# Tempered cross-attention and the last expert stage in one loop of 86 slots

## The diff under test

One loop of 86 slots holds both stages. Beside slot t's cross-attention, a tile of four sequences whose cross-attention is done goes through normalisation, routing and the four experts, spread over nine slots (OPENED to CLOSED); its pieces stand at eight or nine fixed points, `experts(t, n)`, between the pieces of the cross-attention on each engine. The gate works on four sequences (GRP = 4) instead of eight. The scores keep four PSUM banks; the other four are one for small products, one for the network and the output (ps_o), one shared by all hidden values, transposes and routing of the experts (ps_h), and one for their results (ps_d). `use` numbers the fills of ps_h in the order in which TensorE makes them. The weights' products run before the loop. Means and reciprocal roots of the normalisations go to GpSimd, with pow instead of ScalarE's square root. The functions mixed_experts, route, hidden_expert and normed_expert are gone.

```diff
-    GRP = 8
-    RING = 13
+    GRP = 4
+    RING = GRP + 5
...
-        ps_f, ps_h1, ps_h2, ps_t = ps_z[0:3, 0:N], ps_z[0:H, N:2 * N], ps_z[0:H, 2 * N:3 * N], ps_z[:, 3 * N:4 * N]
+        ps_m, ps_o, ps_h, ps_d = ps("ps_m"), ps("ps_o"), ps("ps_h"), ps("ps_d")
+        ps_x, ps_q, ps_k, ps_v = ps_m[:, 0:P], ps_m[:, P:2 * P], ps_m[:, 2 * P:2 * P + K], ps_m[0:K, 3 * P:4 * P]
+        ps_oT, ps_y = ps_x, ps_q
+        ps_f, ps_h1, ps_h2, ps_t = (ps_o[0:rows, 0:N] for rows in (3, H, H, P))
+        bank = ps_h[:, :].rearrange("p (i t) -> p i t", i=T)
+        down = ps_d[:, :].rearrange("p (i d) -> p i d", i=T)
...
+        OPEN = LAST + T + 1
+        SLOTS = 4 * (TILES - 1) + OPEN + 8
...
+        OPENED, GATED, TURNED, MIXED, SECOND, TURNED2, CLOSED = (OPEN + n for n in (0, 1, 2, 3, 4, 6, 7))
+
+        def uses_of(t):
+
+            order = []
+            if (j := tile(t, SECOND)) is not None:
+                order += [("pre1", j, 0)]
+            if (j := tile(t, OPENED)) is not None:
+                order += [("turn", j, 0), ("pre0", j, 0), ("router", j, 0)]
+            if (j := tile(t, GATED)) is not None:
+                order += [(k, j, n) for n in range(4) for k in ("gate", "up")][:7]
+            if (j := tile(t, TURNED)) is not None:
+                order += [("up", j, 3), ("T0", j, 0)]
+            if (j := tile(t, TURNED2)) is not None:
+                order += [("T1", j, 0)]
+            if (j := tile(t, TURNED)) is not None:
+                order += [("relu", j, n) for n in range(2)]
+            if (j := tile(t, MIXED)) is not None:
+                order += [("me", j, n) for n in range(2)] + [("ml", j, n) for n in range(4)]
+            return order
+
+        use = {u: n for n, u in enumerate(u for t in range(SLOTS) for u in uses_of(t))}
...
         @block.tensor
         def _(pe):
...
+            def fill(kind, j, n=0):
+
+                wait(pe, emptied, use[kind, j, n])
+
+            def holds(kind, j, n=0):
+
+                pe.wait_ge(emptied, use[kind, j, n] + 1)
+
+            def product(name, n):
+                w_hi, w_lo = c.f1_parts[name]
+                nc.tensor.matmul(ps_h[:, :], w_hi[:, n, :], m_hi[:, :, :], start=True, stop=False)
+                nc.tensor.matmul(ps_h[:, :], w_hi[:, n, :], m_lo[:, :, :], start=False, stop=False)
+                nc.tensor.matmul(ps_h[:, :], w_lo[:, n, :], m_hi[:, :, :], start=False, stop=True).then_inc(filled, 1)
...
+            def hidden(kind, j, n, name):
+                fill(kind, j, n)
+                product(name, n)
+
+            def downs(expert, j, units, w2, some):
+                if some[0] == 0:
+                    holds(*{"a": ("up", j, 3), "b": ("me", j, 1), "d": ("ml", j, 3)}[expert])
+                    wait(pe, down_done, result[expert, j])
+                for i in some:
+                    for n, unit in enumerate(units):
+                        ins = nc.tensor.matmul(ps_d[:, i * P:i * P + P], hid[unit][:, i, :], w2[:, n, :],
+                                               start=n == 0, stop=n == len(units) - 1)
+                if some[-1] == T - 1:
+                    ins.then_inc(down_ps, 1)
+
+            def turned(k, j):
+                pe.wait_ge(rows_ready, rows[k, j] + 1)
+                fill(f"T{k}", j)
+                for i in range(T):
+                    ins = nc.tensor.transpose(ps_h[:, i * P:i * P + P], full[k][:, i, :], c.ident[:, :])
+                ins.then_inc(filled, 1)
...
+            def experts(t, n):
+
+                first, gate, middle, mixed = tile(t, OPENED), tile(t, GATED), tile(t, TURNED), tile(t, MIXED)
+                second, rest, last, closed = tile(t, SECOND), tile(t, SECOND + 1), tile(t, TURNED2), tile(t, CLOSED)
...
+                if n == 1 and first is not None:
+                    pe.wait_ge(xm_ready, first + 1)
+                    fill("turn", first)
+                    for i in range(T):
+                        ins = nc.tensor.transpose(ps_h[:, i * P:i * P + P], xm[:, i, :], c.ident[:, :])
+                    ins.then_inc(filled, 1)
...
+                    pe.wait_ge(mr_ready, first + 1)
+                    fill("pre0", first)
+                    for i in range(T):
+                        ins = nc.tensor.matmul(ps_h[:, i * P:i * P + P], mr[:, i, :], c.f1_ce[:, :], start=True, stop=True)
+                    ins.then_inc(filled, 1)
+                if n == 4 and first is not None:
+                    fill("router", first)
+                    for i in range(T):
+                        ins = nc.tensor.matmul(ps_h[:, i * E:i * E + E], mr[:, i, :], f["router"][:, :], start=True, stop=True)
+                    ins.then_inc(filled, 1)
+                if n in (5, 6) and second is not None:
...
+                    downs("d", rest, range(4), f["ml_2"], (2, 3))
+                if gate is not None and 1 <= n <= 7:
+                    if n % 2:
+                        hidden("gate", gate, n // 2, "sw_1")
+                    else:
+                        hidden("up", gate, n // 2 - 1, "sw_3")
+                if n == 0 and middle is not None:
+                    hidden("up", middle, 3, "sw_3")
+                if n == 1 and middle is not None:
+                    turned(0, middle)
+                if n == 2 and last is not None:
+                    turned(1, last)
+                if n in (3, 4) and middle is not None:
+                    holds("T0", middle)
+                    fill("relu", middle, n - 3)
+                    nc.tensor.matmul(ps_h[:, :], f["f1"][:, n - 3, :], hT[0][:, :, :], start=True, stop=True).then_inc(filled, 1)
+                if n >= 5 and middle is not None:
+                    downs("a", middle, range(4), f["sw_2"], ((0, 1), (2,), (3,))[n - 5])
+                if n == 2 and closed is not None:
+                    holds("T1", closed)
+                    wait(pe, down_done, result["gen", closed])
+                    for i in range(T):
+                        ins = nc.tensor.matmul(ps_d[:, i * P:i * P + P], hT[1][:, i, :], f["gen"][:, :], start=True, stop=True)
+                    ins.then_inc(down_ps, 1)
+                if mixed is not None and 1 <= n <= 2:
+                    hidden("me", mixed, n - 1, "me")
+                if mixed is not None and 3 <= n <= 6:
+                    hidden("ml", mixed, n - 3, "ml_1")
...
+                spread = step(t, SPREAD)
+
+                def turn_heads(groups):
+                    for r in groups:
+                        for j in range(GROUP):
+                            ins = nc.tensor.transpose(ps_s[0:K, r, j * P:j * P + P], d[:, spread % RING, r, j, :], c.ident[:, :])
+                        ins.then_inc(pT_ps, 1)
+
+                if tile(t, TURNED) is not None:
+                    experts(t, 0)
                 if (s := step(t, SCORE)) is not None:
...
+                if k is not None:
+                    pe.wait_ge(in_ready, k + 1)
+                    wait(pe, bias_ready, 1)
+                    wait(pe, lt_ready, k)
+                    wait(pe, o_ready, t - 1 - VALUE + 1)
+                    for n, data in enumerate((heads(sims[:, :, :]), heads(t_max[:, k % 2, :, :]), ent[:, :])):
+                        nc.tensor.matmul(ps_f, c.w["x1_pick"][:, 3 * n:3 * n + 3], data, start=n == 0, stop=False)
+                    nc.tensor.matmul(ps_f, c.w["x1_less"][0:1, :], c.ones_row[0:1, 0:N], start=False, stop=True).then_inc(f_ps, 1)
+                if tile(t, TURNED) is None:
+                    experts(t, 0)
...
+                experts(t, 1)
                 if k is not None:
                     pe.wait_ge(f_ready, k + 1)
                     nc.tensor.matmul(ps_h1, c.w["x1_w1"][:, :], feats[:, :], start=True, stop=True).then_inc(h1_ps, 1)
...
+                experts(t, 2)
+                if k is not None:
+                    pe.wait_ge(h1_ready, k + 1)
+                    nc.tensor.matmul(ps_h2, c.w["x1_w2"][:, :], h1[:, :], start=True, stop=True).then_inc(h2_ps, 1)
+                    pe.wait_ge(h2_ready, k + 1)
+                    nc.tensor.matmul(ps_t, c.w["x1_w3"][:, :], h2[:, :], start=True, stop=True).then_inc(t_ps, 1)
...
+                    pe.wait_ge(lt_ready, min((t - GATE) // GRP + 1, B // GRP))
...
+                experts(t, 3)
...
+            def experts(t, n):
...
+                if gate is not None and n % 2:
+                    full_bank("gate", gate, n // 2)
+                    nc.scalar.activation(sg[:, :, :], bank, ACT.Silu).then_inc(emptied, 1)
...
+                if mixed is not None and 1 <= n <= 2:
+                    full_bank("me", mixed, n - 1)
+                    nc.scalar.activation(hid[3 + n], bank, ACT.Gelu, bias=c.f1_me_b[:, n - 1:n]).then_inc(emptied, 1)
+                if mixed is not None and 3 <= n <= 6:
+                    full_bank("ml", mixed, n - 3)
+                    nc.scalar.activation(hid[n - 3], bank, ACT.Gelu, bias=f["ml_b1"][:, n - 3:n - 2]).then_inc(emptied, 1)
+
...
+            def after(ins):
+
```

(133 more changed lines are left out.)

712 lines of the change are left out of this document (220 added, 492 removed).

## The computation

```python
# tempered cross-attention: query is the normalised x, key and value the context
    qk = jnp.einsum('bhqd,bhkd->bhqk', Q, K)
    scores = qk / math.sqrt(dk)
    mean_sim = scores.mean(axis=(-2, -1))
    max_sim = scores.max(axis=-1).mean(axis=-1)
    probs = jax.nn.softmax(scores, axis=-1)
    entropy_proxy = jnp.var(probs, axis=-1, ddof=1).mean(axis=-1)
    feats = jnp.stack([mean_sim, max_sim, entropy_proxy], axis=-1)
    hidden = jax.nn.gelu(_linear(feats, w1, b1), approximate=False)
    hidden = jax.nn.gelu(_linear(hidden, w2, b2), approximate=False)
    log_t = jnp.clip(_linear(hidden, w3, b3), LOG_T_MIN, LOG_T_MAX)
    t = jnp.exp(log_t)[..., None]
    attn_scores = qk / (2.0 * t)
    attn = jax.nn.softmax(attn_scores, axis=-1)
    attn = jnp.nan_to_num(attn, nan=0.0)
    out = jnp.einsum('bhqk,bhkd->bhqd', attn, V)
    out = out.transpose(0, 2, 1, 3).reshape(b, sq, d)
    return _linear(out, Wo, bo)
...
# last expert stage: x is the normalised x, two of four experts for each token
    logits = jnp.einsum('bsh,he->bse', x, router_w) + router_b + load_balancer
    rw, sel = jax.lax.top_k(logits, K)
    rw = jax.nn.softmax(rw, axis=-1)
    e0 = jax.nn.silu(x @ sw_w1) * (x @ sw_w3) @ sw_w2
    eq = x @ me_eq_w + me_eq_b
    sym = (eq @ me_wv + me_bv) @ me_wo + me_bo
    e1 = jax.nn.gelu(sym @ me_c1w + me_c1b, approximate=False) @ me_c2w + me_c2b
    syn = x @ ce_syn_w + ce_syn_b
    attn = (syn @ ce_wv + ce_bv) @ ce_wo + ce_bo
    h2 = _layer_norm(syn + attn, ce_n1g, ce_n1b)
    ff = jax.nn.relu(h2 @ ce_f1w + ce_f1b) @ ce_f2w + ce_f2b
    h2 = _layer_norm(h2 + ff, ce_n2g, ce_n2b)
    e2 = h2 @ ce_gen_w + ce_gen_b
    e3 = jax.nn.gelu(x @ ml_w1 + ml_b1, approximate=False) @ ml_w2 + ml_b2
    stack = jnp.stack([e0, e1, e2, e3], axis=2)
    gathered = jnp.take_along_axis(stack, sel[..., None], axis=2)
    return (rw[..., None] * gathered).sum(axis=2)
```

## The kernel as it stood

| | |
|---|---|
| time, median of 3 | 3442.69 us |
| profiled execution, its time | 3446.33 us |
| profiled execution, its span | 3444.6 us |
| TensorE matmul busy | 2936.3 us (85%) |
| VectorE busy | 2399.1 us (70%) |
| ScalarE busy | 1932.4 us (56%) |
| GpSimd busy | 1199.4 us (35%) |
| mean granted TensorE clock | 0.929 of full speed |

### Profiler output for the unedited kernel

The page is one execution under the profiler, slowest core; times in us unless marked ns, Lnnn a source line. Parts: engine busy times, 40 slices in busy tenths (PEclk is TensorE's granted clock), DMA queues, the critical chain, the costliest instruction groups (busy, mean ns, idle before and its releaser), DMA issues. The chain is left out here.

```text
span 3444.6 us, 75484 instructions
## 1 busy us (share of the span) xinstructions
PE 2936.3 (85%) x24978; PEld 2446.2 (71%) x24978; DVE 2399.1 (70%) x5559; ACT 1932.4 (56%) x4193; POOL 1199.4 (35%) x1163
## 2 busy tenths in 40 slices
PE   5999999799999999689978999956777787899877
PEld 3666666688888888589876777744666577788766
DVE  5777776567767667556557999978888855434387
ACT  3555555466665566355545666646787784224332
POOL 0000000335655555524346565535666660000010
PEclk9999999799999999899999999966898886899998
DMA  4444445000000000123321000000000000000001
GB/s 124 131 129 129 129 129 156 18 1 11 12 13 11 13 13 12 46 79 88 83 76 29 0 0 0 0 1 1 1 2 1 2 1 1 1 0 1 0 19 31
DMA packets 203535, 128.84 MB, mean 37 GB/s; under 512 B 14238, under 2 KB 195460, under 8 KB 202628
## 3 DMA queue, kind: packets, MB, share of 16 engines
q1 hardware_dynamic: 195076, 108.57, 10.7%
q0 software_dynamic: 8192, 16.79, 1.7%
HBM read 34.82 MB, written 90.51 MB: 36 GB/s over the span
## 5 line engine op out<-in xcount | busy, mean ns | idle before, releaser
L1418 POOL TENSOR_TENSOR a_qk<-a_qkv 128x2048 f32<-128x2048 f32 x64 | 235.4, 3679 | 167.5 <-ACT a_qkv L1393 167.4
L866 POOL TENSOR_TENSOR x_p<-x_p,x_rz 128x1232 f32<-128x1232 f32 x64 | 143.7, 2246 | 325.4 <-DVE x_rz L999 306.1
L1353 PE MATMUL a_ps_s<-a_qk,w_ident 128*128 128x256 f32 x1024 | 233.7, 382 | 2.2 <-POOL a_qk L1418 2.0
L1400 ACT ACTIVATE a_r<-a_o,w_a_rows 128x128 f32<-128x128 f32 x512 | 221.4, 525 | 2.1 <-DVE a_o L1444 2.1
L1353 PEld LDWEIGHTS a_ps_s<-a_qk,w_ident 128*128 128x128 f32 x1024 | 191.0, 191 | 28.5 <-POOL a_qk L1418 4.3
L2233 POOL TENSOR_TENSOR f1c_xr<-f_hi,f_lo 128x512 f32<-128x512 f32 (+1 forms) x16 | 20.4, 1279 | 531.8 <-POOLq L101 423.1
L847 POOL MEMSET x_one<- 128x1 f32 x1 | 0.1, 98 | 588.3 <-POOLq L101 588.3
L456 DVE TENSOR_REDUCE a_nmax<-a_ps_s 128x4 f32<-128x512 f32 x256 | 159.0, 684 | 57.6 <-PE a_ps_s L269 57.6
L1220 POOL DMA_INDIRECT f_yg<-f_rows_out,f_index x128 | 121.9, 952 | 214.0 <-DMA f_rows_out<-f_yo 154.4
L1371 PEld LDWEIGHTS a_ps_y<-w_a_o,a_r 128*128 128x128 f32 x1024 | 123.1, 197 | 83.6 <-issue 69.1
L1371 PE MATMUL a_ps_y<-w_a_o,a_r 128*128 128x128 f32 x1024 | 134.1, 286 | 47.2 <-DVE x L1459 47.0
(11 more groups left out here) (484 smaller groups left out, 9404.1 us busy)
## 6 DMA issues: line engine op xcount, KB each, us to landing
f_rows_in<-a_zeros SPq DMA_DIRECT2D x31, 1088.0 KB, 5.4
f_rows_out<-a_zeros SPq DMA_DIRECT2D x31, 1088.0 KB, 8.8
f_xin<-f_rows_in SPq DMA_DIRECT2D x135, 64.0 KB
f_rows_out<-f_yo SPq DMA_DIRECT2D x135, 64.0 KB
out<-x SPq DMA_DIRECT2D x16, 256.0 KB, 2.3
f_raw<-in_late_f SPq DMA_DIRECT2D x2, 1408.0 KB, 6.5
w_ctx<-in_ctx SPq DMA_DIRECT2D x1, 2464.0 KB
f_rows_in<-f_xr,f_where POOLq DMA_INDIRECT x128, 2.3
```

Of the source, the lines that this page charges most:

```text
L866: nc.gpsimd.tensor_tensor(wide, wide, rz[:, :].unsqueeze(2).broadcast_to([P, HEADS, K]), ALU.mult).then_inc(p_ready, 1)
L1353: ins = nc.tensor.matmul(ps_s[u % 2][:, 0:HEADS * HEADS], c.ident[:, :], qk[:, u % 2, k, :, :], start=k == 0, stop=k == HD - 1)
L1400: ins = nc.scalar.activation(r[:, u % 2, :, :, a], o[:, u % 2, :, :].rearrange("p h d -> p d h"), ACT.Copy, scale=c.w["a1_rows"][:, a:a + 1])
L1418: nc.gpsimd.tensor_tensor(qk[:, u % 2, :, :, :], qkv[:, u, 0, :, :].unsqueeze(3).broadcast_to(full), qkv[:, u, 1, :, :].unsqueeze(2).broad ...
```

## A guess before measuring

TensorE was taken to bound the merged loop: 803 us of work plus gates 52, opening 29, closing 45, bank 73 and weights 23 made 1025 instead of 1165 us, so 3310 us, range 3215 to 3420.

## On the chip

Slower: a run takes 1.6% more time than it did.

The changed kernel takes 3498.48 us (median) against 3445.53 us before: it is slower, by a ratio of 1.016 (95% interval 1.0148 to 1.0171). The profiled execution took 3507.41 us; its span of 3505.6 us is 61.0 us more than before.

What follows compares the result with a forecast made beforehand.

Steps and rivals of the forecast that it cites:

- TensorE's work, put at 803 us: Merged loop, TensorE at full clock: 357 us for 64 sequences, 295 hidden layers, 119 normed expert, 32 routing; 803 us.
- The allowances for waiting, 199 us: Stops added to TensorE's sum in the loop: gates 52 us, opening slots 29, closing slots some 45, PSUM bank 73.
- a third of the time in which the one PSUM bank is emptied: Shared expert bank: twenty fills a tile, each emptied in 0.69 us; a third stays uncovered, 73 us.
- half of what sixteen gates cost on GpSimd: Sixteen gates instead of eight, 6.5 us extra GpSimd idle each, give 104 us; expert work fills half, leaving 52 us.
- The ends: Loop's opening and closing: eighteen opening slots without expert work cost 1.6 us each, 29 us; closing slots some 45 us.
- The weights' chains: Chains of the weights, expected to stay at 23 us.
- TensorE is the engine with most work: In one loop TensorE has most work, 803 us at full clock; VectorE comes close behind with about 770 us.
- The way in which it could come out slower: Bank's round trips hide nothing: 73 us a tile of four sequences, about 3550 us in all; slower given chance 0.14.

## Afterwards

### Why the prediction was wrong

The forecast was 140 us less, 3310 us; the kernel went from 3445.53 to 3498.48 us, 1.6% more.

**The main cause: overlap had to pay first for what the new form costs, and it paid too little.** With the cross-attention alone in the new loop, the loop takes 728 us, where its own stage took 585; with the experts alone it takes 891 us, where normalisation and experts took 563. So the two parts got 471 us dearer (1619 instead of 1148 us). Together they take 1209 us: overlap hides 410 us of 1619. The difference, 471 - 410 = 61 us, is the difference of the profiled spans (3505.6 - 3444.6 us); that it fits to the microsecond is luck, since the loop is counted from 2297 us, 3 us after its first instruction, and the stages ahead of it ended 3 us earlier. Not all of the 471 us need be the form's own price: alone, TensorE had a granted clock of 0.80 (cross-attention, 2400 to 2900 us) and 0.86 (experts), in the full loop 0.96, and the runs do not separate this from the price of the form. The idea that the two stages fill each other's gaps was right; that each brings its old price into the loop was wrong.

**Where the 471 us come from.** The experts were three stages in which the products of one tile filled one bank while another was emptied, and TensorE was busy 295 of 304 us. In the loop one bank serves all fills of a tile. Alone, a tile takes 53.5 instead of 34.8 us: TensorE waits 16 us a tile instead of 4.5, 14 of them for that bank, and is busy 37.5 instead of 30.3 us. With a second bank for four of the fills the last tile's period, which has hardly any cross-attention beside it, fell from 53.5 to 45.4 us. The cross-attention, alone, takes 10.28 instead of 7.99 us a sequence. There is a gate for every four sequences, and one buffer of squares, with the keys behind it on GpSimd: a ring of 8.2 us in each plain slot. The starts of the blocks of keys give an estimate of how the 143 us split. Plain slots lie 8.22 us apart in the new loop and 7.18 in the old stage, which is 67 us over 64 sequences. Forty slots with their gates took 429.75 us (2408.54 to 2838.29) and 340.96 us (2413.05 to 2754.01), so that a gate adds 10.1 us in the new loop and 10.8 in the old: sixteen instead of eight make 75 us.

**The term of the sum that failed: TensorE's work, put at 803 us.** It took busy times of the old stages, scaled them by the granted clock to full speed, and added them up: 50.2 us a tile. The loop's TensorE is busy 954 us, 151 more: 56.2 us a tile in the steady part (419 / 500 of 67.0 us) at a clock of 0.96, and in the first 145 us at 0.63. The scaling to full speed is most of the miss. As they stood, the old busy times were 440 us for the cross-attention, 295, 135 and 55, in all 925 us; the loop's mean granted clock was 0.90, against 0.86 in the old stages together, and the old cross-attention had shown what a single stage can have: 0.83 in the mean and 0.65 in its opening (2290 to 2430 us). With 925 us the same sum gives 1147 us, 18 us less than before instead of 140. The row of the old cross-attention (length, then TensorE's busy time first; the granted clock is the 0.83):

```profile
2279.00:2864.00 585.00, 439.75 (x4594) 338.55 (x4594) 456.91 (x633) 438.39 (x945) 354.42 (x257) 0.83 0.01 1
```

For the other 29 us the rows show one source: a stream cut into short pieces between waits was busy for longer. The first of the three matmuls of a product, the one behind the wait, took 531 ns in the loop, and 417 and 395 ns in the two products of the old stage.

**The allowances for waiting, 199 us, measured 255 us.** The forecast let a third of the time in which the one PSUM bank is emptied stay uncovered (73 us), and half of what sixteen gates cost on GpSimd (52 us). Both were of the right size. Without the gate the kernel takes 3443.74 us, so sixteen gates cost 55 us, or 64 by the profiled spans. TensorE's waits for an emptied bank are 39.6 us of the steady 500, which over sixteen tiles would be 85 us (an estimate; the bank is filled 22 times a tile, where the forecast had twenty). The ends were too small: with sixteen tiles at 67.0 us the loop has 137 us left for opening and closing, for which 74 us (29 + 45) were put beside sixteen tiles of 58.0 us ((803 + 52 + 73) / 16). The weights' chains, put at 23 us, took 17; the other 6 us of the old stretch were the normalisation. But the waits are many, and one that is taken away is replaced: giving four fills of a tile a second bank brought 2 us (3496.63 us), because TensorE then waited for VectorE to empty that bank.

**What sets the pace.** "TensorE is the engine with most work" was right. With 7.2 us more of its work in a tile the mean pace rose from 65.3 to 72.5 us, and the kernel to 3623.07 us; with 2.57 us less of ScalarE's table loads it did not move (3506.12 us). TensorE is 84% busy and yet had no slack for this work. The likely reason, read from its waits and not tested by itself, is that its instructions go in order and its 10.8 idle us a tile lie in front of pieces that cannot start. Its work is not all that sets the pace, either: with the blocks of keys ahead of the squares on GpSimd, and TensorE's work unchanged, the kernel took 3538.02 us, 40 us more. Whether VectorE has slack was not tested.

**Where the 61 us lie in time.** The steady pace of 67.0 us is 1.9 us below the two old stages in turn (34.1 + 34.8 us, the first from five rounds of eight sequences in 341.0 us), 30 us over sixteen tiles. But the long loop opens for 148 us before the first tile starts, with 8.8 us for a slot where the old stage opened with 5.65, and closes slowly. What lies beyond sixteen tiles at the steady pace is 137 us, where the old stages had 46 (1148 - 16 x 68.9 us): 91 us more, against the 30 us gained.

**The way in which it could come out slower** was that the bank's round trips hide nothing, 73 us a tile and 3550 us in all. The loop took 67.0 us a tile in its steady part: they are hidden in part, and the time lies between the forecast and that case.

**The range** (3215 to 3420 us) had no room for a loop in which each part alone is dearer than its stage was.

### What to carry to other kernels

Before two stages are put into one in-order loop, price each in its new form, alone: fewer banks and buffers can cost as much as the overlap returns; and look at the granted clock there, which may be lower alone than together. Take busy times at the clock that they had: scaled to full clock they made 803 us here, as they stood 925, and the loop needed 954. Even that is a lower bound, since a busiest engine can be without slack at 84%. A long pipeline pays for its opening and closing at every execution. When a wait is taken away from a loop, look for the wait that takes its place before counting the gain.

### What the runs showed of the hardware

Taking 28 of 42 product matmuls out of each tile, 6.4 us of TensorE's work at 0.23 us from start to start, shortened a tile by 1.1 us only (0.4 us in the ten full periods), while the granted clock of the steady part fell from 0.96 to 0.88. TensorE's busy time of a full period fell by 2.6 us only, from 56.2 to 53.6 us (402.25 / 500 of 66.6 us), so the rest of the saving went into slower matmuls, and its waiting rose by 2.2 us. After a gate's waits, 0.72 and 0.83 us in the 3 us before, the changed kernel's products start 0.43 us apart instead of 0.23:

```profile
2833.32 0.40 PE L1643 MATMUL x_ps_h<-x_m_lo,f_me_hi 128*128 128x512 f32 x1
2833.55 0.39 PE L1644 MATMUL x_ps_h<-x_m_hi,f_me_lo 128*128 128x512 f32 x1
...
2838.07 0.63 PE L1643 MATMUL x_ps_h<-x_m_lo,f_ml_hi 128*128 128x512 f32 x1
2838.50 0.63 PE L1644 MATMUL x_ps_h<-x_m_hi,f_ml_lo 128*128 128x512 f32 x1
```

The granted clock of the first pair is 1.00, that of the second 0.50 (the figure behind the five busy times):

```profile
2833.30:2833.90 0.60, 0.60 (x4) 0.22 (x2) 0.60 (x2) 0.54 (x4) 0.16 (x1) 1.00 0.00 0
2837.50:2839.20 1.70, 1.70 (x8) 1.32 (x6) 0.43 (x2) 0.63 (x2) 1.28 (x7) 0.50 0.23 65
```

The Trainium skill, "TensorE: Matmul & The Clock Gate", Part 1, says that the array runs either at 1.2 or at 2.4 GHz, depending on how busy it was; the two spacings, 0.43 and 0.23 us, and the two granted clocks, 0.50 and 1.00, agree.

GpSimd's power of a small tile is dear: a mean of 1323 ns over two sizes (1038 ns for 128x4, 1666 ns for 128x8), against 198 ns for a product of the same size (groups by line of the changed kernel):

```profile
L1960 POOL TENSOR_TENSOR x_nm<-x_nm,x_minus 128x4 f32<-128x4 f32 (+1 forms) x33 | 43.7, 1323 | 2.7
...
L1961 POOL TENSOR_TENSOR x_nm<-x_nm 128x4 f32<-128x4 f32 (+1 forms) x33 | 6.5, 198 | 2.6
```
